# Attention and mixture-of-experts layer: q and k through DRAM, layer norm on VectorE, scores over 128 rows

## The chip, the cores and the metric

The kernel runs on one core of a Trainium2 chip. The metric is the device time of one execution in microseconds. Before the change three runs took 2416.14, 2411.37 and 2415.31 us, median 2415.31. Engines are named as in the profile: PE (TensorE), PEld (its weight loads), ACT (ScalarE), DVE (VectorE), POOL (GpSimd), SP (SyncE, which here only issues transfers).

## The reference

The input x has 8 batches of 1024 tokens of 512 numbers. The output is x plus two branches of xn = layernorm(x):

```python
xn = (x - mean) / sqrt(var + 1e-5)
q, k, v = (xn @ W.T + b).reshape(b, 16, 1024, 32)        # a plain reshape: head h is tokens 64 h .. 64 h + 63
scores = where(i - 128 <= j < i + 128, q @ k.T, 0) * 32 ** -0.5
out = softmax(scores) @ v                                # the zeros outside the band take part in the softmax
top1 = argmax(xn @ w_router); gate = its softmax probability
expert e takes its first 320 tokens: y = (silu(t @ w_gate[e]) * (t @ w_up[e])) @ w_down[e]
return x + attention + gate * y                          # tokens over the capacity get no y
```

## The kernel before, in words

The first part (to about 1640 us) is the attention and the routing, the second (32 experts) is not touched by the change. The first part runs in 32 *quarters* of 256 tokens, which are four heads of one batch. A quarter is eight *steps* T = 0 to 7, one for each tile of 128 queries of every head. While the scores and probabilities of quarter q are worked on, quarter q+1 is projected and quarter q+2 is normalised. Each engine has its own program, written out by hand as a function for each action and a `step(s)` that calls them in a fixed order; engines and transfers meet only at semaphores. An instruction that waits holds up all that stands behind it on its engine.

*q and k.* In T = 0 to 3 PE projects (`project`, L314): for q and then k four blocks f of 128 outputs by 256 tokens, 12 fp32r matmuls each. ACT adds the bias on the way into the tile `stage` (`stage_out`, L629). POOL splits each block into a high part and a rest (`stage_split`, L1189 and L1191). In `stage` a block has 128 partitions, which are four chunks c of 32 numbers d of a head; the scores want d on the partitions and the chunks behind each other. So SP moves the 32-row pieces one by one (`move`, L1364): 8 transfers of 64 KB for half of q or k and one part or the other, into rows 0 to 31 (high) and another 32 rows (rest) of `q_land` or `ks`. A third set of 32 rows is a second copy of the high part, by one transfer within the tile (`double`, L1374). With q as (high, rest, high) and k as (high, high, rest), one product over 96 rows is the sum of three products of parts. POOL copies q_land into `qn` with the chunks innermost (`copy_q`, L1202), a fourth of the tile in each of T = 4 to 7. `scores` (L386) then takes 128 queries from qn as weights and 384 keys (256 at the ends) from ks, and waits for the copy of its own query tiles and for all transfers of ks. It runs one step ahead: the scores of the next quarter's first tile stand in T = 7.

*After the scores.* DVE masks and takes row maxima into `prob` (`masked`, L915), ACT takes exponentials (L660), PE turns them (L400), ACT and DVE bring them back as `probT` (L674, L926), PE weighs v (L417). DVE adds the bias to v in T = 5 and 6 (`v_add`, L840).

*Layer norm.* DVE takes the statistics in T = 2 (`norm_stats`, L803), POOL makes 1/sqrt by Newton steps in T = 3 (`newton_steps`, L1152 to L1158) and applies the pass over 128x512 numbers in T = 4 and 5 (`layer_norm`, L1168), then adds x + xn in T = 6 and 7 (`residual`, L1173). PE turns xn in T = 7 (L300).

*Finished rows.* When a batch's attention is over, its eight tiles of 128 rows are finished in the next steps, one tile a step: SP loads x + xn (`late_load`, L1401), POOL adds it to the attention (`late_add`, L1232), SP stores the sum twice (L1409, L1410). A late load waits for the late add of the tile before it, as both use one buffer. This falls into the last steps of a batch's fourth quarter and into the quarter behind it.

*SP's order within a step* is: `double` (T = 2 for q, T = 5 for k), `fetch_v` (T = 7), `late_load`, `move` (T = 0, 1 for q, T = 2, 3 for k), `store_v` (T = 6), the stores of xn, the loads of x (T = 0), the late stores.

Of the kernel before, what the change touches and what calls it, by code (L numbers as in the profile page):

```python
# [6 lines left out]
ALU = mybir.AluOpType  # L7
# [23 lines left out]
def build(nc, x, Wq, bq, Wk, bk, Wv, bv, w_router, w_gate, w_up, w_down, out):  # L31
# [38 lines left out]
    v_rows = nc.dram_tensor("v_rows", [TOK, E], F32, kind="Internal").ap()  # L70
    slot_table = nc.dram_tensor("slot_table", [SLOTS, 2], F32, kind="Internal").ap()
# [43 lines left out]
    with ExitStack() as ctx:  # L115
# [112 lines left out]
        s_q = [sem(f"s_q{i}") for i in range(3)]  # L228
        s_k = [[sem(f"s_k{i}{j}") for j in range(3)] for i in range(2)]
        s_v = [sem(f"s_v{i}") for i in range(2)]  # L230
        s_copy = sem("s_copy")
# [34 lines left out]
        def landing(q, which):  # L266
            return (q_land, s_q, 0, 1, 2) if which == 0 else (ks[q % 2], s_k[q % 2], 0, 2, 1)
# [11 lines left out]
        def pe_program(engine):  # L279
# [94 lines left out]
            def scores(s, g):  # L374
# [5 lines left out]
                for half in range(2):  # L380
                    w.wait_ge(s_k[q % 2][half], 128 * (q // 2 + 1))
                w.wait_ge(s_k[q % 2][2], 16 * (q // 2 + 1))
# [220 lines left out]
        def act_program(engine):  # L603
# [17 lines left out]
            def stage_out(q, which, f):  # L621
                half = f // 2
                w.wait_ge(s_proj, 2 * KT * q + KT * which + f + 1)
                w.wait_ge(s_wraw[which], 32)
                if which:
                    w.wait_ge(s_q[half], 128 * (q + 1))
                elif q:
                    w.wait_ge(s_k[(q - 1) % 2][half], 128 * ((q - 1) // 2 + 1))
                e.activation(stage[:, 1, f, :], p_proj[:, f % 2, 0:QT], ACT.Identity,  # L629
                             bias=bias[:, which, f:f + 1]).then_inc(s_pout, 1)  # L630
# [164 lines left out]
        def dve_program(engine):  # L795
# [19 lines left out]

            def weights_lo(i):
# [133 lines left out]
            def step(s):  # L950
# [102 lines left out]
            norm_scale(0)  # L1053
            weights_lo(0)
# [7 lines left out]
            norm_scale(1)  # L1062
            for t in range(TPQ):
                v_add(0, t)
# [37 lines left out]
        def pool_program(engine):  # L1102
# [58 lines left out]
            def layer_norm(tt):  # L1161
                q, j = divmod(tt, TPQ)
                w.wait_ge(s_newton, 12 * (q + 1))
                if q:
                    w.wait_ge(s_xturn, tt - TPQ + 1)
                    w.wait_ge(s_xnst[j], 16 * q)
                    w.wait_ge(s_resadd, tt - TPQ + 1)
                e.tensor_scalar(xn[:, j, :], res[:, tt % XR, :], moments[:, j, 0:1], rstd[:, j:j + 1], ALU.subtract,  # L1168
                                ALU.mult).then_inc(s_xn, 1)

# [14 lines left out]
            def stage_split(q, which, f):  # L1185
                n = 2 * KT * q + KT * which + f
                hi, lo = stage[:, 0, f, :], stage[:, 1, f, :]
# [5 lines left out]
            def copy_q(q, j):  # L1193
                for half in range(2):
                    w.wait_ge(s_q[half], 128 * (q + 1))
                w.wait_ge(s_q[2], 16 * (q + 1))
# [4 lines left out]
                dst = qn[:].rearrange("p (g t) c -> p g t c", g=QH)  # L1201
# [32 lines left out]
            def step(s):  # L1234
# [63 lines left out]
            for tt in range(TPQ):  # L1298
                layer_norm(tt)
            for tt in range(TPQ):  # L1300
                residual(tt)
            for which in range(2):
                for f in range(KT):
                    stage_split(0, which, f)
            newton_steps(1)
            for tt in range(TPQ, 2 * TPQ):
                layer_norm(tt)
# [30 lines left out]
        def sp_program(engine):  # L1338
# [16 lines left out]
            def move(q, which, half):  # L1355
                dst, landed, hi_row, lo_row, _ = landing(q, which)
                w.wait_ge(s_plo, 2 * KT * q + KT * which + 2 * half + 2)
                if which == 0:
# [3 lines left out]
                for part, row in ((0, hi_row), (1, lo_row)):  # L1362
                    for c4 in range(4):
                        e.dma_start(  # L1364
                            dst[row * D:(row + 1) * D, 8 * half + c4:8 * half + c4 + 5:4, :].bitcast(F32),
                            stage[c4 * D:(c4 + 1) * D, part, 2 * half:2 * half + 2, :],
                        ).then_inc(landed[half], 16)

            def double(q, which):
                dst, landed, hi_row, _, again = landing(q, which)  # L1370
                n = q + 1 if which == 0 else q // 2 + 1
                for half in range(2):
                    w.wait_ge(landed[half], 128 * n)
                e.dma_start(dst[again * D:(again + 1) * D, :, :].bitcast(F32),  # L1374
                            dst[hi_row * D:(hi_row + 1) * D, :, :].bitcast(F32)).then_inc(landed[2], 16)
# [36 lines left out]
            def step(s):  # L1412
                q, T = divmod(s, NT)
                ahead = q + 1 < NQ
                if ahead:
                    if T == 2:
                        double(q + 1, 0)
                    if T == 5:
                        double(q + 1, 1)
# [3 lines left out]
                if ahead:  # L1423
                    if T < 4:
                        move(q + 1, T // 2, T % 2)
# [36 lines left out]
            for half in range(2):  # L1462
                move(0, 0, half)
            double(0, 0)
            for half in range(2):
# [75 lines left out]
```

## Time and profile before

| | |
|---|---|
| profiled execution | 2414.24 us, span 2412.5 us |
| PE busy | 2281.1 us, 95% |
| DVE, ACT, POOL busy | 1608.2, 1500.4, 1576.8 us (67%, 62%, 65%) |
| chain that ended last | PE 73%, ACT 7%, SP's queue 5%, DVE 5%, POOL 4% |
| SP's queue of moves on that chain | L1364, 4% |
| q_land<-stage and ks<-stage | 512 transfers each, 64 KB |
| q_land<-q_land and ks<-ks | 32 transfers each, 512 KB |

The page gives each engine's busy time, the share of the chain of waits that ended last, and groups of instructions by line. A timeline lists instructions in order, and in brackets how long the engine had been idle before one and what ended that. "x24" are 24 instructions of one kind in a row; the duration reaches to the end of the last. PEclk is the granted clock of PE: 1.00 is the 2.4 GHz level, 0.5 the 1.2 GHz level, and a figure between them is a mean.

### The profile page before, as it was taken

Reading aid. Unit: us, or ns where it says so; the run is one execution under the profiler, and the core shown is the slowest. Engines: PE = TensorE matmul, PEld = TensorE weight load, DVE = VectorE, ACT = ScalarE, POOL = GpSimd, SP = SyncE. Lnnn points to the kernel's source line nnn. Section 1 sums busy time; section 2 is a strip of 40 time slices with the busy share of each in tenths; the row PEclk is TensorE's granted clock in tenths of the full one; section 3 lists DMA queues with packets and bytes.
Section 4 is the critical chain, followed back from the end, with each engine's and each line's share of the span. In section 5 each row is a group of like instructions: output and inputs, shape, how many; then the busy total and the mean of one; then the engine's idle time right before and its main releaser. Section 6 shows DMA issues by size and latency. Waiting matters only on the chain.

```text
span 2412.5 us, 54870 instructions
## 1 busy us (share of the span) xinstructions
PE 2281.1 (95%) x19764; PEld 2014.2 (83%) x19764; DVE 1608.2 (67%) x4247; ACT 1500.4 (62%) x4302; POOL 1576.8 (65%) x1885
## 2 busy tenths in 40 slices
PE   5999999999999999999999999978999999999998
PEld 4888878888888888888887888857889898989897
DVE  3777767777777767777777787775555555555543
ACT  2677767777777767777776776773444444444442
POOL 6566765676666766676677666626767666666663
PEclk8999999999999999999999999988999999999999
DMA  5545665665575575576566557447656565656561
GB/s 158 121 122 119 188 153 125 162 169 131 140 207 120 126 210 123 123 189 154 123 161 174 131 139 198 109 127 252 221 193 216 177 226 180 210 180 212 184 209 54
DMA packets 359119, 393.05 MB, mean 163 GB/s; under 512 B 170686, under 2 KB 236350, under 8 KB 356800
## 3 DMA queue, kind: packets, MB, share of 16 engines
q1 hardware_dynamic: 336832, 339.30, 51.4%
q0 software_dynamic: 22016, 50.24, 6.2%
q8 instruction: 158, 2.59, 0.5%
q14 instruction: 113, 0.93, 0.1%
HBM read 196.50 MB, written 105.01 MB: 125 GB/s over the span
## 4 chain that ended last, share of the span: by engine, by line
PE 73%; ACT 7%; SPq 5%; DVE 5%; POOL 4%; issue 3%; DMA 3%; POOLq 0%; ACTq 0%; DVEq 0%
PE p_proj L314 14%; PE p_score L541 9%; PE p_turn L541 9%; PE p_turn L400 8%; PE p_proj L563 7%; PE p_proj L324 6%; PE p_score L386 5%; PE p_att L417 4%; ACT prob L660 4%; SPq L1364 4%; PE p_att L563 4%; PE p_misc L366 2%; DVE prob L915 2%; PE p_misc L514 2%; PE p_misc L437 1%
## 5 line engine op out<-in xcount | busy, mean ns | idle before, releaser
L915 DVE CUSTOM_DVE_ANT_0 prob<-p_score,mask 128x384 f32<-128x384 f32 x768 | 581.1, 831 | 193.4 <-PE p_score L386 186.1
L660 ACT ACTIVATE prob<-prob,neg_max 128x384 f32<-128x384 f32 (+1 forms) x1024 | 595.1, 582 | 16.6
L400 PE MATMUL p_turn<-ident,prob 128*128 128x128 f32 x2816 | 440.9, 280 | 34.5 <-ACT prob L660 34.5
L400 PEld LDWEIGHTS p_turn<-ident,prob 128*128 128x128 f32 x2816 | 335.2, 143 | 77.1 <-ACT prob L660 43.5
L314 PE MATMUL p_proj<-xt,wt 128*128 128x256 f32 x3072 | 387.7, 282 | 8.7 <-DVE xt L833 5.7
L314 PEld LDWEIGHTS p_proj<-xt,wt 128*128 128x128 f32 x3072 | 380.0, 190 | 14.7 <-issue 13.5
L674 ACT ACTIVATE probT<-p_turn 128x512 f32<-128x512 f32 x448 | 262.7, 587 | 150.4 <-PE p_turn L400 150.4
L386 PE MATMUL p_score<-ks,qn 96*128 96x384 f32 (+1 forms) x1024 | 310.4, 379 | 35.7 <-DMA ks<-ks 23.4
L1189 POOL CAST stage<-stage 128x256 fp32r<-128x256 f32 x256 | 101.6, 397 | 365.6 <-ACT stage L629 365.1
L1202 POOL CAST qn<-q_land 96x1024 fp32r<-96x1024 f32 x128 | 258.4, 2021 | 0.0
L541 PE MATMUL p_score<-xe,wsplit 128*128 128x320 f32 x1536 | 253.9, 315 | 3.7 <-DVE hid L1032 2.3
L737 ACT ACTIVATE wsplit<-wraw 128x2048 fp32r<-128x2048 f32 x96 | 180.0, 1908 | 119.2 <-PE p_att L563 118.4
L541 PE MATMUL p_turn<-xe,wsplit 128*128 128x320 f32 x1536 | 247.0, 310 | 0.0
L541 PEld LDWEIGHTS p_score<-xe,wsplit 128*128 128x128 f32 x1536 | 232.1, 190 | 8.7 <-DVE hid L1032 2.7
L1284 POOL TENSOR_TENSOR wsplit<-wraw,wsplit 128x2048 fp32r<-128x2048 f32 x32 | 156.2, 4882 | 126.1 <-ACT wsplit L737 126.1
L541 PEld LDWEIGHTS p_turn<-xe,wsplit 128*128 128x128 f32 x1536 | 231.6, 188 | 0.0
L755 ACT ACTIVATE hparts<-hid 128x320 fp32r<-128x320 f32 x128 | 60.4, 472 | 270.3 <-DVE hid L1032 270.3
L386 PEld LDWEIGHTS p_score<-ks,qn 96*128 96x128 f32 x1024 | 162.2, 195 | 59.0 <-DVE row_max L915 19.4
L417 PE MATMUL p_att<-probT,vn 128*32 128x128 f32 x5632 | 209.9, 280 | 0.0
L1015 DVE TENSOR_TENSOR wsplit<-wraw,wsplit 128x2048 fp32r<-128x2048 f32 x64 | 149.9, 2343 | 79.6 <-ACT wsplit L737 79.6
L1191 POOL TENSOR_TENSOR stage<-stage 128x256 fp32r<-128x256 f32 x256 | 187.8, 734 | 20.5
L324 PE MATMUL p_proj<-wt,xt 128*128 128x512 f32 x768 | 191.2, 398 | 3.2 <-issue 3.2
(136 smaller groups left out, 4075.2 us busy)
## 6 DMA issues: line engine op xcount, KB each, us to landing
q_land<-stage SPq DMA_DIRECT2D x512, 64.0 KB, 2.0
ks<-stage SPq DMA_DIRECT2D x512, 64.0 KB, 2.1
wraw<-in_L_ffn_w_gate SPq DMA_DIRECT2D x32, 1024.0 KB, 5.7
wraw<-in_L_ffn_w_up SPq DMA_DIRECT2D x32, 1024.0 KB, 6.7
wraw<-in_L_ffn_w_down SPq DMA_DIRECT2D x32, 1024.0 KB, 5.1
res<-in_L_attn_x SPq DMA_DIRECT2D x64, 256.0 KB, 3.1
sum_rows<-res SPq DMA_DIRECT2D x64, 256.0 KB, 3.1
xn_rows<-xn SPq DMA_DIRECT2D x64, 256.0 KB, 3.1
```

The lines of the kernel that those rows point to most:

```text
L314: m = e.matmul(p_proj[:, r, 0:QT], wt[:, which, a, k, f * P:(f + 1) * P], xt[:, b, k, :], start=i == 0, stop=i == 3 * KT - 1)
L324: m = e.matmul(p_proj[:, t, :], xt[:, a, k, t * P:(t + 1) * P], wt[:, 2, b, k, :], start=i == 0, stop=i == 3 * KT - 1)
L386: e.matmul(p_score[:, g % 2, 0:CH * nj * TT], qn[:, row + T * TT:row + (T + 1) * TT, :].rearrange("p t c -> p (t c)"), ks[q % 2][:, :, row ...
L400: m = e.transpose(p_turn[:, n % 2, g * P:(g + 1) * P], prob[:, (s * QH + g) % SR, jj * P:(jj + 1) * P], ident[:])
L417: m = e.matmul(p_att[g * D:(g + 1) * D, col:col + P], vn[:, q % 2, first + jj, g * D:(g + 1) * D], probT[:, turn_no[s, jj] % PR, g * P:(g ...
L541: m = e.matmul(bank[:, n % 2, 0:CAP], wsplit[:, i % RS, a, k, f * P:(f + 1) * P], xe[:, x_ % 2, b, k, :], start=j == 0, stop=j == 3 * KT - 1)
L563: m = e.matmul(ybank[n % 3][0:wd, :], hparts[:, a, f, r * P:r * P + wd], wsplit[:, i % RS, b, f, :], start=j == 0, stop=j == 3 * KT - 1)
L660: a = e.activation(prob[:, slot, 0:wd], prob[:, slot, 0:wd], ACT.Exp, bias=neg_max[:, par, T, g:g + 1], scale=SCALE, accum_out=row_sum[:, ...
L674: e.activation(probT[:, n % PR, :], p_turn[:, n % 2, :], ACT.Copy).then_inc(s_turned[0], 1)
L915: e.tensor_tensor_reduce(prob[:, slot, 0:CH * wd].rearrange("p (t c) -> p c t", c=CH), p_score[:, g % 2, 0:CH * wd].rearrange("p (c t) -> ...
L1191: e.tensor_tensor(lo.bitcast(F32R), lo, hi, ALU.subtract).then_inc(s_plo, 1)
L1202: e.tensor_copy(dst[:, :, cut, :], src[:, :, cut, :]).then_inc(s_copy, 1)
```

## The change

q and k no longer go from `stage` to their places within the chip's memory. `stage` is laid out with the two parts of a block side by side. `put` writes half of q or of k, both parts, from 128 partitions to the DRAM tensor `qk_rows` (512 KB, rows of 2 KB); `get` reads a part back three times into the three sets of 32 rows (3 x 512 KB, rows of 1 KB). That is 4 puts and 6 gets a quarter. A put waits for the gets of the quarter before; ACT's `stage_out` waits for one put of the half that it overwrites.

`layer_norm` goes from POOL's program to DVE's, to the same steps T = 4 and 5, behind the masks of the step and before the copy to probT. Its waits stay the same.

`qn` and the two `ks` get 128 partitions; POOL fills them with zeros once at the start, and the scores take all 128 rows, of which 96 are written as before.

```diff
+    qk_rows = nc.dram_tensor("qk_rows", [2, E, 2, QT], F32, kind="Internal").ap()
-        qn = sb1("qn", [96, QT, CH], F32R)
-        ks = [sb1(f"ks{i}", [96, CH, QT], F32R) for i in range(2)]
-        stage = sb1("stage", [P, 2, KT, QT])
+        qn = sb1("qn", [P, QT, CH], F32R)
+        ks = [sb1(f"ks{i}", [P, CH, QT], F32R) for i in range(2)]
+        stage = sb1("stage", [P, KT, 2, QT])
         def landing(q, which):
-            return (q_land, s_q, 0, 1, 2) if which == 0 else (ks[q % 2], s_k[q % 2], 0, 2, 1)
+            return (q_land, s_q, 48 * (q + 1)) if which == 0 else (ks[q % 2], s_k[q % 2], 48 * (q // 2 + 1))
 # ACT, stage_out
                 if which:
-                    w.wait_ge(s_q[half], 128 * (q + 1))
+                    w.wait_ge(s_put[0][half], 16 * (q + 1))
                 elif q:
-                    w.wait_ge(s_k[(q - 1) % 2][half], 128 * ((q - 1) // 2 + 1))
+                    w.wait_ge(s_put[1][half], 16 * q)
 # DVE, step
+                    if T in (4, 5):
+                        layer_norm((q + 2) * TPQ + T - 4)
                 if s < NS:
                     turned(s)
 # DVE, start
             norm_scale(0)
+            for tt in range(TPQ):
+                layer_norm(tt)
             weights_lo(0)
...
             norm_scale(1)
+            for tt in range(TPQ, 2 * TPQ):
+                layer_norm(tt)
             for t in range(TPQ):
                 v_add(0, t)
 # POOL, step and start
-                    if T in (4, 5):
-                        layer_norm((q + 2) * TPQ + T - 4)
...
-            for which in range(2):
-                for f in range(KT):
-                    stage_split(0, which, f)
+            for n, whole in enumerate((qn, ks[0], ks[1])):
+                w.wait_ge(s_zero, n)
+                e.memset(whole[:].bitcast(F32), 0.0).then_inc(s_zero, 1)
+                if n < 2:
+                    for f in range(KT):
+                        stage_split(0, n, f)
             newton_steps(1)
-            for tt in range(TPQ, 2 * TPQ):
-                layer_norm(tt)
             for j in range(4):
                 copy_q(0, j)
 # SP
+            def put(q, which, half):
                 w.wait_ge(s_plo, 2 * KT * q + KT * which + 2 * half + 2)
+                if q:
+                    _, landed, n = landing(q - 1, which)
+                    w.wait_ge(landed, n)
+                e.dma_start(qk_rows[which, 2 * half * P:(2 * half + 2) * P].rearrange("(f p) a t -> p f (a t)", p=P),
+                            stage[:, 2 * half:2 * half + 2].rearrange("p f a t -> p f (a t)")).then_inc(
+                                s_put[which][half], 16)
+            def get(q, which):
+                dst, landed, _ = landing(q, which)
+                if which:
+                    w.wait_ge(s_zero, 2 + q % 2)
+                for half in range(2):
+                    w.wait_ge(s_put[which][half], 16 * (q + 1))
                 if which == 0:
                     w.wait_ge(s_copy, 4 * q)
                 elif q >= 2:
                     w.wait_ge(s_score, (q - 1) * NT * QH)
+                for row, part in enumerate(((0, 1, 0), (0, 0, 1))[which]):
+                    e.dma_start(dst[row * D:(row + 1) * D, :, :].bitcast(F32),
+                                qk_rows[which, :, part, :].rearrange("(c d) t -> d c t", d=D)).then_inc(landed, 16)
 # SP, step
                     if T == 2:
-                        double(q + 1, 0)
-                    if T == 5:
-                        double(q + 1, 1)
+                        get(q + 1, 0)
+                    if T == 4:
+                        get(q + 1, 1)
...
                     if T < 4:
-                        move(q + 1, T // 2, T % 2)
+                        put(q + 1, T // 2, T % 2)
```

## Rows read from the trace of the kernel before

**Rows 1.** The page, busy us (share of the span) and instructions.
```profile
PE 2281.1 (95%) x19764; PEld 2014.2 (83%) x19764; DVE 1608.2 (67%) x4247; ACT 1500.4 (62%) x4302; POOL 1576.8 (65%) x1885
```
**Rows 2.** Timeline of PE: start, us, instruction, [idle before]; four quarters' first projections, one wait.
```profile
115.26 3.06 PE L314 MATMUL p_proj<-xt,wt 128*128 128x256 f32 x24 [0.18 <-DVE xt L833]
...
162.79 2.96 PE L314 MATMUL p_proj<-xt,wt 128*128 128x256 f32 x24 [0.18 <-DVE xt L833]
...
257.74 2.96 PE L314 MATMUL p_proj<-xt,wt 128*128 128x256 f32 x24 [0.18 <-DVE xt L833]
...
306.23 0.77 PE L386 MATMUL p_score<-ks,qn 96*128 96x256 f32 x2 [5.08 <-DMA ks<-ks]
...
1531.89 3.06 PE L314 MATMUL p_proj<-xt,wt 128*128 128x256 f32 x24 [0.18 <-DVE xt L833]
```
**Rows 3.** Waits of the whole span: us in total, times, longest us.
```profile
PE p_score L386 <- DMA ks<-ks: 23.4, 5, 5.1
...
PE p_score L386 <- POOL qn L1202: 7.8, 2, 4.0
```
**Rows 4.** Busy us by stretch; the last three: granted clock, DMA share, GB/s.
```profile
306.00:312.00 6.00, 5.77 (x49) 5.25 (x50) 4.48 (x12) 3.67 (x13) 4.67 (x4) 0.65 1.03 338
```
**Rows 5.** Timeline of SP's queue, an ordinary quarter and one behind a batch's end.
```profile
230.98 12.42 SPq L1364 DMA_DIRECT2D ks<-stage  x16
...
282.40 7.12 SPq L1364 DMA_DIRECT2D ks<-stage  x8
...
291.19 5.07 SPq L1364 DMA_DIRECT2D ks<-stage  x8
```
**Rows 6.** Chain of waits that ended last, 296 to 304 us: start, us, what.
```profile
298.98 7.02 DMA ks<-ks
```
**Rows 7.** Timeline of POOL: the start, an ordinary quarter, one behind a batch's end.
```profile
52.64 7.49 POOL L1202 CAST qn<-q_land 96x1024 fp32r<-96x1024 f32 x4
...
239.20 2.03 POOL L1202 CAST qn<-q_land 96x1024 fp32r<-96x1024 f32 x1
...
287.22 1.28 POOL L1232 TENSOR_TENSOR ao<-ao,late 128x512 f32<-128x512 f32 x1
288.46 2.05 POOL L1202 CAST qn<-q_land 96x1024 fp32r<-96x1024 f32 x1
```
**Rows 8.** Transfers by line: count, KB each, median us to landing.
```profile
ks<-ks SPq DMA_DIRECT2D x32, 512.0 KB, 4.3
v_rows<-stage_v SPq DMA_DIRECT2D x32, 512.0 KB, 2.8
```
**Rows 9.** One line, L861: count, ns min/median/max, first and last start.
```profile
L861 DVE CAST top_f<-top_i x32: 169/169/1492, 56.8 to 1547.5; 128x2 f32<-128x2 uint32 x32
```
**Rows 10.** One line, L803: the same columns.
```profile
L803 DVE BATCH_NORM_STATS2 stats<-res x64: 660/674/698, 6.8 to 1503.4; 128x6 f32<-128x512 f32 x64
```
**Rows 11.** Timeline of DVE, steps T = 4 to 6 of an ordinary quarter.
```profile
240.65 0.67 DVE L926 COPY probT<-p_turn 128x512 f32<-128x512 f32 x1
241.77 0.84 DVE L915 CUSTOM_DVE_ANT_0 prob<-p_score,mask 128x384 f32<-128x384 f32 x1 [0.45 <-PE p_score L386]
...
250.84 0.69 DVE L840 TENSOR_TENSOR stage_v<-p_proj,bias_v 128x512 f32<-128x512 f32 x1 [1.80 <-PE p_proj L324]
```
**Rows 12.** Timeline of PE: two scores, 24 projection matmuls, and what follows.
```profile
222.96 0.60 PE L386 MATMUL p_score<-ks,qn 96*128 96x384 f32 x2
223.40 3.00 PE L314 MATMUL p_proj<-xt,wt 128*128 128x256 f32 x24
226.24 0.60 PE L400 MATMUL p_turn<-ident,prob 128*128 128x128 f32 x4
```
**Rows 13.** Timeline of PE at the start: two waits.
```profile
16.57 1.08 PE L300 MATMUL p_proj<-ident,xn 128*128 128x128 f32 x4 [1.41 <-POOL xn L1168]
...
61.45 0.21 PE L358 MATMUL p_misc<-onehot,tri 128*128 128x32 bf16 x1 [7.79 <-DVE onehot L866]
```
**Rows 14.** Timeline of POOL at the start: a fill of 384 columns.
```profile
0.93 0.42 POOL L1113 MEMSET mask<- 128x384 f32 x1
```

More of the change, by code:

```diff
@@ L227, in build @@
         s_projv, s_vadd, s_vst = sem("s_projv"), sem("s_vadd"), sem("s_vst")
-        s_q = [sem(f"s_q{i}") for i in range(3)]
-        s_k = [[sem(f"s_k{i}{j}") for j in range(3)] for i in range(2)]
+        s_q, s_k = sem("s_q"), [sem(f"s_k{i}") for i in range(2)]
+        s_put = [[sem(f"s_put{i}{j}") for j in range(2)] for i in range(2)]
         s_v = [sem(f"s_v{i}") for i in range(2)]
-        s_copy = sem("s_copy")
+        s_copy, s_zero = sem("s_copy"), sem("s_zero")
         s_logit, s_logT, s_logturn, s_route = sem("s_logit"), sem("s_logT"), sem("s_logturn"), sem("s_route")
@@ L379, in scores @@
                 w.wait_ge(s_copy, 4 * q + T // 2 + 1)
-                for half in range(2):
-                    w.wait_ge(s_k[q % 2][half], 128 * (q // 2 + 1))
-                w.wait_ge(s_k[q % 2][2], 16 * (q // 2 + 1))
+                w.wait_ge(s_k[q % 2], 48 * (q // 2 + 1))
                 w.wait_ge(s_whi, 3 * KT)
@@ L814, in norm_scale, with layer_norm @@
                                 ALU.add).then_inc(s_seed, 1)
+            def layer_norm(tt):
+                q, j = divmod(tt, TPQ)
+                w.wait_ge(s_newton, 12 * (q + 1))
+                if q:
+                    w.wait_ge(s_xturn, tt - TPQ + 1)
+                    w.wait_ge(s_xnst[j], 16 * q)
+                    w.wait_ge(s_resadd, tt - TPQ + 1)
+                e.tensor_scalar(xn[:, j, :], res[:, tt % XR, :], moments[:, j, 0:1], rstd[:, j:j + 1], ALU.subtract,
+                                ALU.mult).then_inc(s_xn, 1)
             def weights_lo(i):
@@ L1159, in newton_steps @@
                     n += 4
[L1161 to L1169, printed above, removed]
             def residual(tt):
@@ L1193, in copy_q @@
             def copy_q(q, j):
-                for half in range(2):
-                    w.wait_ge(s_q[half], 128 * (q + 1))
-                w.wait_ge(s_q[2], 16 * (q + 1))
+                w.wait_ge(s_q, 48 * (q + 1))
                 if q:
@@ L1353, in norm_out @@
                 e.dma_start(xn_rows[tt * P:(tt + 1) * P, :], xn[:, j, :]).then_inc(s_xnst[j], 16)
-            def move(q, which, half):
-                dst, landed, hi_row, lo_row, _ = landing(q, which)
+            def put(q, which, half):
                 w.wait_ge(s_plo, 2 * KT * q + KT * which + 2 * half + 2)
+                if q:
+                    _, landed, n = landing(q - 1, which)
[9 more added lines that the diff above has]
+                    w.wait_ge(s_put[which][half], 16 * (q + 1))
                 if which == 0:
@@ L1361, in move @@
                     w.wait_ge(s_score, (q - 1) * NT * QH)
[L1362 to L1375, printed above, removed]
+                for row, part in enumerate(((0, 1, 0), (0, 0, 1))[which]):
+                    e.dma_start(dst[row * D:(row + 1) * D, :, :].bitcast(F32),
+                                qk_rows[which, :, part, :].rearrange("(c d) t -> d c t", d=D)).then_inc(landed, 16)
             def store_v(q):
@@ L1461, in sp_program @@
                 load_x(tt + TPQ)
[L1462 to L1465, printed above, removed]
-                move(0, 1, half)
-            double(0, 1)
+            for which in range(2):
+                for half in range(2):
+                    put(0, which, half)
+                get(0, which)
             store_v(0)
```

9 lines of the change are left out of this document (4 added, 5 removed).

## The prediction

> **What bounds the kernel now.** First the page's busy shares: TensorE (PE) 95%, every other engine under 68% [rows 1]. So time can be won only where PE waits, and lost where something new makes it wait. Next the timeline of PE, at the first projection matmul of each quarter, gives the length of the quarters: two ordinary ones take 257.74 - 162.79 = 94.95 us, 47.475 each. From the quarter that begins at 115.26 to the one at 1531.89 there are 29: 1416.63 us, where 29 x 47.475 = 1376.78. The 39.85 us above that belong to seven quarters, one behind each end of a batch but the last [rows 2].
>
> The list of waits says where: PE waits for the scores' operands seven times, 23.4 + 7.8 = 31.2 us in all; one of them, at 306.23, is 5.08 us [rows 2, 3]. Five name the transfer ks<-ks and two POOL's copy into qn. The two I read as the same wait, for in the code this matmul asks only for the first of four copies, and POOL has that early (290.5 here, below). Behind the wait the mean granted clock is 0.65, between the 1.2 and the 2.4 GHz level, with PE idle before it [rows 4]; that is the rest of the 39.85.
>
> Why ks is late is in SP's timeline. In an ordinary quarter the sixteen moves of k are out by 243.4 (230.98 + 12.42). Behind a batch's end loads and stores of finished rows stand between them: the first eight take 282.40 to 289.52, the second eight start at 291.19 [rows 5], and the doubling is issued at 298.98. It lands 7.02 us later, at 306.0 [rows 6], and PE goes on at 306.23. Eight moves take 5.07 us, 0.634 each: the queue, not the bytes, is late.
>
> **The change, part by part.** *Transfers.* 34 a quarter become 4 puts and 6 gets: of issue 34 x 0.634 = 21.6 us become 6.3. In the quarter of rows 5: the last put of k stands behind a late load, which waits for POOL's late add, over at 287.22 + 1.28 = 288.50 [rows 7]. Load and put are issued by 289.6. A put is 512 KB from 128 rows to DRAM, as v_rows<-stage_v, which lands in 2.8 us [rows 8]: 291.8 from issue at 289.0. The two stores go out meanwhile. Three gets are issued by 291.8 + 3 x 0.634 = 293.7. For their landing the nearest row is ks<-ks, the same 512 KB into 32 rows: 4.3 us in the median [rows 8], 7.02 here [rows 6]. That is 298.0 to 300.7. PE reaches the scores at 306.23 - 5.08 = 301.15, so by either value the wait goes, and with it the slow clock: seven times, -39.85 us. Were the three gets served one after the other at 4.3 each, the last would land at 291.8 + 12.9 = 304.7 and 3.5 of the 5.08 us would stay; that is the dear end. What is late next behind a batch's end is POOL, but its first copy of q ends at 288.46 + 2.05 = 290.5 [rows 7], ten us before PE asks. In ordinary quarters PE doesn't wait for ks, and the shorter queue gives nothing. ScalarE's waits for the staging tile get shorter too (one put instead of eight moves), under PE's work: nothing.
>
> *Layer norm.* Two passes a quarter leave POOL, which is not on the path: nothing won there. On VectorE (DVE) no row shows this pass. Below stands the smallest pass, 0.169 us, above it the statistics over the same 128x512 tile, 0.674 [rows 9, 10]; I take 0.674, the same size. The first pass stands in step T=4 before the copy at 240.65, and it now waits for the last Newton operation, which is over when POOL begins its copy at 239.20: 1.4 us early. Queued behind it are the copy to probT and the next step's masks. But that copy lasts 2.03 us [rows 7], and the trace shows that such a neighbour counts: the cast of two columns that takes 0.169 us took 1.492 in its first run, at 56.8 [rows 9], where four of POOL's copies ran back to back from 52.64 to 60.13 [rows 7]. So I add a wait until 241.25, 0.6 us. In T=5 POOL has finished its next copy before the slot, 0. The sum is 0.6 + 2 x 0.674 = 1.95 us a quarter; the ends are 2 x 0.169 = 0.34 and 2 x (2.03 + 0.674) = 5.4. DVE's own idle time takes that up before PE asks: 0.45 before 241.77 and 1.80 before 250.84, 2.25 us [rows 11]. So 0 us on the path; without that cover each us costs a us in each of 30 quarters.
>
> On this the Trainium skill speaks against the change: the page "SBUF — State Buffer", section "Who interferes with whom", says that a VectorE copy or tensor_scalar in a two-port mode and a GpSimd instruction exclude each other for the whole instruction. The 1.492 us agree with it. By the same skill, "VectorE: DVE Perf Modes", section "The perf-mode tier table", this fp32 pass would run in such a mode and take, by the cycle table above it, an estimated (58 + 256)/0.96 = 327 ns instead of 0.674; the sum would be 1.25 us a quarter instead of 1.95, hidden either way.
>
> *Scores over 128 rows.* Projections over 128 rows: 24 matmuls of 256 columns in 226.24 - 223.40 = 2.84 us, 0.462 ns a column. The scores over 96 rows: two of 384 in 223.40 - 222.96 = 0.44 us, of which 768 x 0.462 = 0.355 is columns; 0.085 is left, about a weight load [rows 12]. A column costs the same at 96 and at 128 rows, so 0. Bounds: those 0.085 us gone or doubled in all 512 pairs, 43 us either way if PE were the bound throughout; I keep the row's 0.
>
> *Start.* PE's wait of 1.41 us for xn at 16.57 goes; of the 7.79 at 61.45, behind POOL's copies, a part [rows 13]. Three zero fills of 4096 columns come to POOL, at 0.42 us for 384 [rows 14] 4.5 us each; the first two lie under the projections, the third before the second Newton steps, where DVE now waits with v_add behind it. From -9.2 (both waits gone) to +9 (two fills on the path) I take -2.7: the 1.41, which surely goes, and the 1.32 that the one cast of rows 9 lost to POOL's copies (1.492 - 0.169), which now begin earlier.
>
> Sum, against the profiled execution's 2414.24 us (span 2412.5; median of the runs 2415.31): 2414.24 - 39.85 - 2.7 + 0 = 2371.7, so 2372.
>
> **The rivals.** *The gets land late* (half or more of the seven stalls stays). For: the engines' DMA share is 1.03 just behind the stall [rows 4], and the change moves more bytes. Against: 3 us of margin by the median. Price: 3.5/5.08 of 39.85 = 27.5 stay, 2399.
>
> *It doesn't do what it says*: SP is held at each late load by POOL's adds, not by its issues, and k stays as late. For: the late add at 287.22, which SP waits for [rows 7]. Against: 5 us of moves and five small issues stood between that add and the doubling. Price: only the start's 2.7, 2411.5: no change.
>
> *VectorE is overrun a little*: 0.5 us a quarter beyond the cover, 15 us of 30 quarters: 2387.
>
> *The slower side: DVE locked out at both passes.* The place is T=4 and T=5, where each pass meets a whole copy of POOL: 5.4 us against 2.25 of cover, 3.15 lost in 30 quarters = 94: 2466. It decides from 2.25 + 42.35/30 = 3.66 us a quarter on. For: the 1.492 us [rows 9]. Against: in T=5 POOL next waits for DVE itself, and in T=4 only 0.6 us of its copy are left.
>
> **How the numbers follow.** The forecast holds 0.73 (2360 to 2382: the start's bounds, and a few tenths of a us left at some batch ends), late gets 0.09, no effect 0.05, a little overrun 0.07, lock-out 0.06. Faster by over 0.2% (4.8 us, about what a measurement here can tell): 0.73 + 0.09 + 0.07 = 0.89; within it 0.05; slower 0.06. The range reaches over the little overrun toward the late gets, 2358 to 2396, and leaves out two in ten.
>
> **What would show it.** Right: seven quarters of about 47.5 us where there were 52 to 54; no PE wait for ks, and no stretch at a lower granted clock behind a batch's end; SP with ten qk_rows transfers a quarter; the same columns' price for 128x384 scores; DVE's new pass at 0.3 to 0.7 us, longer by what is left of POOL's copy in T=4. Wrong: PE waits at T=7 for the gets (late gets), quarters above 47.5 us everywhere with DVE's idle time at T=6 gone (overrun or lock-out), or the quarter that begins at 115.26 beginning later (the fills).

## The result, and the profile after

The changed kernel takes 2427.42 us (median of four runs, 2422.22 to 2429.85) against 2415.61 (2411.37 to 2416.14) for the kernel before on the same chip: 1.0048 times as long, 95% interval 1.0036 to 1.0061. It was forecast to be faster, 2372; it is slower by half a per cent. The profiled execution took 2422.22 us (span 2420.4); it was the fastest of the four, so the two profiles are 8.0 us apart where the medians are 11.8 apart.

On the page of the profile PE is about as busy as before, DVE is 99 us busier and POOL 124 us less busy [rows 1].

```profile
PE 2289.2 (95%) x19764; PEld 2008.3 (83%) x19764; DVE 1707.2 (71%) x4311; ACT 1507.0 (62%) x4302; POOL 1453.1 (60%) x1824
```

PE's timeline at the same places as in [rows 2]:

```profile
107.70 2.96 PE L315 MATMUL p_proj<-xt,wt 128*128 128x256 f32 x24 [0.18 <-DVE xt L842]
155.70 2.96 PE L315 MATMUL p_proj<-xt,wt 128*128 128x256 f32 x24 [0.18 <-DVE xt L842]
203.74 3.06 PE L315 MATMUL p_proj<-xt,wt 128*128 128x256 f32 x24 [0.18 <-DVE xt L842]
251.87 3.06 PE L315 MATMUL p_proj<-xt,wt 128*128 128x256 f32 x24 [0.18 <-DVE xt L842]
...
299.63 0.48 PE L385 MATMUL p_score<-ks,qn 128*128 128x256 f32 x2 [0.49 <-issue]
...
303.29 2.96 PE L315 MATMUL p_proj<-xt,wt 128*128 128x256 f32 x24
...
1542.83 2.96 PE L315 MATMUL p_proj<-xt,wt 128*128 128x256 f32 x24 [0.18 <-DVE xt L842]
```

Four terms are read from it. The quarter of 115.26 begins at 107.70: -7.6 us. The 29 quarters from there take 1435.1 us instead of 1416.6. Of these 22 are ordinary: most take 48.0 to 48.2 us (203.74 - 155.70 = 48.04), 0.6 longer than before, and four take 48.8 to 48.9; in sum they take 1060.8 us instead of 1044.3: +16.5. The seven long ones are still there (251.87 to 303.29 is 51.42, the others 51.8 to 55.8), in sum 374.3 us instead of 372.3: +2.0. What follows the last start is 3.0 shorter (877.6 for 880.6). Together -7.6 + 16.5 + 2.0 - 3.0 = +7.9, the difference of the two spans.

**Ordinary quarters: DVE.** DVE's timeline in steps T = 4 to 6 (compare [rows 11]), and two POOL instructions beside it:

```profile
234.14 0.86 DVE L822 TENSOR_SCALAR xn<-res,moments,rstd 128x512 f32<-128x512 f32 x1
...
237.49 1.74 DVE L946 TENSOR_TENSOR den<-n_out,e_out 128x16 f32<-128x16 f32 x1
...
241.53 0.55 DVE L822 TENSOR_SCALAR xn<-res,moments,rstd 128x512 f32<-128x512 f32 x1
...
244.96 0.69 DVE L849 TENSOR_TENSOR stage_v<-p_proj,bias_v 128x512 f32<-128x512 f32 x1 [0.71 <-PE p_proj L325]
```
```profile
232.69 2.02 POOL L1206 CAST qn<-q_land 96x1024 fp32r<-96x1024 f32 x1
...
237.18 2.01 POOL L1206 CAST qn<-q_land 96x1024 fp32r<-96x1024 f32 x1
```

The passes take 0.55 when nothing stands beside them and 0.86 behind the first copy, 1.41 in all. The rest is `den`, a product of two small tiles that the change does not touch: it takes 1.74 us for 0.19 (in the quarter of [rows 11] it ran at 243.76, as POOL's pass began). It ends with POOL's second copy, 237.18 + 2.01. That copy has moved there because the pass that filled POOL's time has left. So VectorE has 0.86 + 0.55 + 1.55 = 2.96 us more to do in a quarter.

How it reaches PE is in PE's timeline, in a line of DVE's timeline of before that [rows 11] leaves out, and in the lists of waits of the whole span, before and after:

```profile
241.73 0.39 PE L385 MATMUL p_score<-ks,qn 128*128 128x256 f32 x1 [0.27 <-DVE row_max L924]
```
```profile
244.74 0.69 DVE L840 TENSOR_TENSOR stage_v<-p_proj,bias_v 128x512 f32<-128x512 f32 x1 [0.29 <-PE p_proj L324]
```
```profile
PE p_score L386 <- DVE row_max L915: 3.7, 9, 1.7
PE p_score L385 <- DVE row_max L924: 13.7, 44, 0.8
```

From 230.4 to 244.6 DVE's timeline shows no idle time, and at 241.73, 38.0 us into the quarter, a score on PE waits for the row maxima that DVE writes behind `den`. By then the first pass and `den` have added 0.86 + 1.55 = 2.41 us. In the kernel before DVE was idle for 0.45 and 0.29 us up to that place; its 1.80 us in front of `stage_v` came only at 250.84, 40.6 us into the quarter, too late to cover this wait. The ordinary quarter ends up 0.6 us longer. The Trainium skill, "SBUF — State Buffer", section "Who interferes with whom", has the rule for `den` (a VectorE instruction with two inputs in SBUF contends with a GpSimd instruction that reads SBUF), and the trace agrees for the copies.

**Long quarters: two delays side by side.** DVE's second pass at a batch's end, POOL beside it, and SP's queue in the same quarter (timelines):

```profile
289.04 3.71 DVE L822 TENSOR_SCALAR xn<-res,moments,rstd 128x512 f32<-128x512 f32 x1
```
```profile
289.17 1.31 POOL L1236 TENSOR_TENSOR ao<-ao,late 128x512 f32<-128x512 f32 x1
290.40 2.05 POOL L1206 CAST qn<-q_land 96x1024 fp32r<-96x1024 f32 x1
```
```profile
272.25 1.38 SPq L1376 DMA_DIRECT2D q_land<-qk_rows  x3
273.67 0.49 SPq L1403 DMA_DIRECT2D late<-sum_rows  x1
274.26 0.65 SPq L1361 DMA_DIRECT2D qk_rows<-stage  x1
...
284.76 0.32 SPq L1403 DMA_DIRECT2D late<-sum_rows  x1
285.12 0.72 SPq L1361 DMA_DIRECT2D qk_rows<-stage  x1
...
288.75 1.38 SPq L1376 DMA_DIRECT2D ks<-qk_rows  x3
```

The pass stands for 3.71 us, over both POOL instructions, at each of seven batch ends; PE is delayed by it (its turn at 293.49 waits 1.03 us for probT). At the same time k's gets, issued from 288.75, land at 299.54 by their completion records, and PE's score goes on at 299.63. In all seven long quarters the score starts 0.09 us after the last of k's gets has landed, 47.7 to 49.9 us into the quarter: k's landing is the delay that ends last. Transfers to landing (the page), and the engines' share from q's gets to k's landing (granted clock, DMA share, GB/s at the end), against [rows 4] and [rows 8]:

```profile
qk_rows<-stage SPq DMA_DIRECT2D x128, 512.0 KB, 4.0
q_land<-qk_rows SPq DMA_DIRECT2D x96, 512.0 KB, 7.4
ks<-qk_rows SPq DMA_DIRECT2D x96, 512.0 KB, 7.1
```
```profile
272.00:299.60 27.60, 24.69 (x230) 20.21 (x228) 23.91 (x61) 19.26 (x63) 15.56 (x27) 0.94 0.98 241
```

In the kernel before the same view shows 0.71 from 282 to 299 (0.77 from 281 to 306.2, with the stall):

```profile
282.00:299.00 17.00, 16.04 (x162) 13.32 (x161) 13.96 (x45) 12.83 (x42) 15.39 (x24) 1.00 0.71 190
```

The 16 transfer engines are full there, where before they had room. A quarter now moves 2 MB out and 3 MB back where 3 MB were moved. By the records of single pieces, 1 KB of a get takes 87 ns in the median on one engine (188 GB/s over 16); 2 KB to or from 128 rows take 84 ns (390 GB/s).

### The profile page after: what moved, and what is told of

Its sections match the earlier page's. It is cut to its first block, busy times and chain, and to the rows that moved or that the text cites. A ratio compares the mean times of both kernels' runs of the same rounds, so it can differ in the third digit from the quotient of the medians.

```text
span 2420.4 us, 54043 instructions
## 1 busy us (share of the span) xinstructions
PE 2289.2 (95%) x19764; PEld 2008.3 (83%) x19764; DVE 1707.2 (71%) x4311; ACT 1507.0 (62%) x4302; POOL 1453.1 (60%) x1824
## 4 chain that ended last, share of the span: by engine, by line
PE 72%; DVE 15%; ACT 6%; issue 6%; POOL 1%; DMA 1%; SPq 0%; DVEq 0%; POOLq 0%; ACTq 0%
PE p_proj L315 15%; PE p_score L540 9%; PE p_turn L540 9%; PE p_turn L399 8%; PE p_proj L562 7%; DVE prob L924 7%; PE p_score L385 5%; PE p_att L416 4%; PE p_att L562 4%; PE p_proj L325 3%; ACT prob L659 3%; PE p_misc L367 2%; DVE den L946 2%; PE p_misc L513 2%; PE p_misc L337 1%
## 5 line engine op out<-in xcount | busy, mean ns | idle before, releaser
L385 PE MATMUL p_score<-ks,qn 128*128 128x384 f32 (+1 forms) x1024 | 320.2, 382 | 32.3 <-issue 16.6
L385 PEld LDWEIGHTS p_score<-ks,qn 128*128 128x128 f32 x1024 | 164.2, 193 | 67.2 <-DVE row_max L924 38.8
L1226 POOL TENSOR_TENSOR ao<-far_e,rden 128x128 f32<-128x128 f32 x256 | 94.3, 398 | 207.0 <-DVE far_e L957 207.0
```

What stands on the lines that cost most here:

```text
L385: e.matmul(p_score[:, g % 2, 0:CH * nj * TT], qn[:, row + T * TT:row + (T + 1) * TT, :].rearrange("p t c -> p (t c)"), ks[q % 2][:, :, row ...
```

## The experiments

Medians are set against the kernel before, run beside them (2416.2 to 2416.7). "Excess" is what the seven long quarters of the profiled run have above seven of its ordinary ones.

**Each part alone.** First the pass back on POOL, then the pass alone in the kernel before:

```diff
-    layer_norm((q + 2) * TPQ + T - 4)      # DVE, T in (4, 5)
+    layer_norm((q + 2) * TPQ + T - 4)      # POOL, T in (4, 5)
```

> The changed kernel with the layer norm's pass back on POOL; transfers and zeros stay. Theory L (lock): what the transfers won at the batch ends is lost because VectorE's operations between SBUF tiles wait out POOL's copies and adds (den 1.74 us for 0.18 in ordinary quarters, the second pass 3.71 for 0.55 at each of seven batch ends, with a slow clock behind it). Then here the ordinary quarters are 47.5 again (24 x 0.6 = 14 us less than the changed kernel) and the seven long ones lose most of their 38 us excess; the start gives back up to 8: 2375 to 2385. Rival D (late landings): the gets (7 to 8 us) and the late loads (up to 9.6 us from issue) land late in the fuller queue and set the long quarters whoever runs the norm: long quarters stay 51 to 56, 2412 to 2420.

Measured: 2424.73 us, ratio 1.0041 (1.0026 to 1.0057). Ordinary quarters are 47.45, as theory L said; the excess is 53 us, 13 more than before. Rival D holds at the batch ends, though the time lies above D's range. PE waits there for k, and k's gets need up to 11.2 us each. SP's queue, PE's timeline, and the view of the tile ks from 290 to 312:

```profile
294.31 1.44 SPq L1376 DMA_DIRECT2D ks<-qk_rows  x3
```
```profile
306.58 0.76 PE L385 MATMUL p_score<-ks,qn 128*128 128x256 f32 x2 [5.91 <-issue]
```
```profile
DMA to landing us min/median/max: 6.6/9.0/11.2
```

> The kernel before with only the layer norm's pass moved to VectorE; its 34 transfers and 96 rows stay. Theory L: ordinary quarters lengthen by the same 0.6 us (about 14 us in all), the batch ends lose a part of the 3.2 us of each locked second pass, because the wait for k comes after it and hides some; the start wins some of its 8 us: 2415 to 2430, slower than before. Rival D: the pass itself costs only the 0.6 us a quarter and nothing at the batch ends, and the start is won: 2418 to 2424. The decisive sign is in the trace: by L the second pass takes 3.7 us at the batch ends here too and den 1.7 in the others.

Measured: 2428.21, ratio 1.0053 (1.0036 to 1.0070). Ordinary quarters 48.08, excess 40, the third quarter begins at 110.5, 5 us earlier. The time lies in L's range, and `den` shows L's sign: it takes 48.0 us over the span for 12.4 before. L's other sign is missing: at the batch ends the second pass takes 0.54 to 3.04 us and not 3.7. The parts cost 8.5 and 12.0 us alone and 11.8 together. In the profiles the seven long quarters take 385.1 us with the transfers alone, 376.0 with the pass alone and 374.3 with both, for 372.3 before, so there the two delays do not add up. Why both together are shorter than the transfers alone was not tried; the profile of both is that of its fastest run.

**The lock moved away.** Both passes in T = 4, or POOL's second copy behind the normalization:

```diff
-    if T in (4, 5): layer_norm((q + 2) * TPQ + T - 4)
+    if T == 4:      layer_norm of both tiles                  # e3
...
-    if ahead and T >= 4: copy_q(q + 1, T - 4)                 # e4, POOL
+    if ahead and T >= 4 and T != 5: copy_q(q + 1, T - 4)
     ...
     normalize(s - 2)
+    if ahead and T == 5: copy_q(q + 1, 1)
```

> The changed kernel with both passes of the layer norm in step T=4, so that the second one is over before POOL's late add and copy begin at a batch's end; nothing else moves. Theory L: the second pass takes 0.55 us everywhere, the seven long quarters lose 3 to 5 us each (-20 to -35), ordinary quarters keep their den lock (48.0): 2392 to 2407. Rival D: the long quarters stay, since what they wait for is a landing: 2422 to 2430.

> The changed kernel with POOL's second copy of q (T=5) put behind the normalization, so that it no longer stands beside den; the passes stay where they are. Theory L: den takes 0.18 us again, ordinary quarters are 47.5 (-14 us), and at the batch ends the second pass waits only for the late add (1.3 us instead of 3.4; -2 us each, -14): 2395 to 2405. Rival D: only the ordinary quarters gain: 2411 to 2415.

Measured: e3 2432.96, ratio 1.0080 (1.0063 to 1.0096); e4 2418.12, 1.0018 (1.0007 to 1.0029). Both times lie above the ranges of both theories. In e3 the second pass takes 0.54 at the batch ends, and yet the excess is 47 us: PE, no longer late by DVE, waits for k. In e4 `den` is back at 0.15 and ordinary quarters at 47.45, so the lock is all that the ordinary quarters had lost. At a batch's end the pass waits for the late add alone (`den` still takes 1.2 to 1.7 us there), and PE waits for k. DVE's and PE's timeline of e4:

```profile
236.98 0.15 DVE L946 TENSOR_TENSOR den<-n_out,e_out 128x16 f32<-128x16 f32 x1
...
287.98 1.73 DVE L822 TENSOR_SCALAR xn<-res,moments,rstd 128x512 f32<-128x512 f32 x1
```
```profile
298.75 0.48 PE L385 MATMUL p_score<-ks,qn 128*128 128x256 f32 x2 [4.17 <-issue]
```

The excess is 50 us. Theory L is right for the ordinary quarters and wrong for the long ones. All that follows stands on e4, and asks why k is late.

**Order, or piece size.**

```diff
+    if T == 3: put(q + 1, 1, 1); get(q + 1, 1)    # e5, ahead of late_load
...
-    qk_rows [2, E, 2, QT]                         # e6: get in pieces of 4 KB
+    qk_rows [2, P, 2, KT, QT]
```

> As the kernel with the second copy behind the normalization (2418.1 us, long quarters 50 us above the ordinary ones in sum), with k's last put and its three gets put before the late load in SP's step T=3. So far the lock theory has explained the ordinary quarters alone: with the norm back on POOL the seven long ones stayed, and there k's gets were issued at 294.3 and landed at 306.5, when PE went on at 306.58. Theory Q (order): the put waits behind a late load that waits for POOL's add, and the gets behind two stores; moved ahead, the gets go out some 6 to 7 us earlier and land before PE asks: 2368 to 2380. Rival R (rate): the 16 DMA engines are full there, gets of 1.5 MB in pieces of 1 KB move at about 200 GB/s, so that an earlier issue shares the engines with q's gets and the late loads and lands only 2 to 3 us earlier: 2392 to 2405.

> As the kernel with the second copy behind the normalization (2418.1), with the DRAM tensor laid out so that a get reads and writes pieces of 4 KB instead of 1 KB (heads in another order in ks, put right in the operand's view); order of the queue unchanged. Theory R: the gets move at about twice the rate, land some 4 us earlier, and half or more of the 50 us goes: 2380 to 2396. Rival Q: the issue is what is late, and piece size does not matter much: 2410 to 2418.

> Both of the last two edits together. By either theory k lands before PE asks: long quarters within 1 us of the ordinary 47.45, 2366 to 2374. If the long quarters stay, it is neither: something else at a batch's end (VectorE's second pass behind the late add, POOL's copies) is as late as k.

> The last one with both passes of the layer norm in T=4. If the lock of the second pass beside the late add (some 1.3 us at each of seven batch ends) reaches PE once k is early, this takes 5 to 10 us off it: 2360 to 2368. If VectorE's idle time covers it, or if two passes in T=4 overrun the cover there, it is the same or up to 10 us slower: 2368 to 2380.

Measured: e5 2440.44, ratio 1.0106 (1.0082 to 1.0129); e6 2415.30, 0.9998 (0.9985 to 1.0011); e7 2437.21, 1.0096 (1.0073 to 1.0118); e8 2435.17, 1.0085 (1.0061 to 1.0110). None took away the long quarters: e6 lies in rival Q's range, the others above all of theirs. e6 has an excess of 46 us: a 4 KB piece takes 316 to 324 ns in the median, no more bytes a second than four of 1 KB. In e5 the put goes out 7 us earlier (276.93 for 284.07) and needs 10 us to land beside q's gets; SP waits for it, the late load goes out behind, POOL's late add waits for that, and a second long quarter follows each first (14 instead of 7), where PE waits for v. SP's queue, POOL's timeline and the list of waits of e5:

```profile
276.93 0.37 SPq L1363 DMA_DIRECT2D qk_rows<-stage  x1
287.23 1.39 SPq L1378 DMA_DIRECT2D ks<-qk_rows  x3
288.66 0.90 SPq L1405 DMA_DIRECT2D late<-sum_rows  x1
```
```profile
300.60 1.27 POOL L1236 TENSOR_TENSOR ao<-ao,late 128x512 f32<-128x512 f32 x1 [12.22 <-DMA late<-sum_rows]
```
```profile
PE p_att L416 <- DMA vn<-v_rows: 25.5, 7, 5.2
```

Counted from the quarter's start, the gets go out at 36.1 us for 37.0 in e4, and the late load at 37.5 for 33.0. So e5 did not try gets that are issued 6 to 7 us earlier: on full engines the put lands late, and the earlier place in the queue passes the delay on to another transfer.

**Gets over 96 rows.**

```diff
-    for row, part in enumerate(...): dst[row * D:(row + 1) * D] <- qk_rows[which, :, part]
+    for b in range(4): dst[0:96, 4 heads] <- qk_rows[which, b], outer dimension r = 3      # e9 to e11
+    dst[0:96] <- qk_rows[which], 96 rows of 16 KB, and puts of three parts                 # e13 to e15
```

> As the kernel with the second copy behind the normalization (2418.1 us, 50 us in seven long quarters), with gets that fill 96 partitions at once: DRAM keeps three parts (hi, hi, lo or hi, lo, hi), eight puts a quarter write them (3 MB instead of 2), and four gets each write 96 rows of 4 KB instead of three of 32 rows. In the traces a piece of a get into 32 rows takes 87 ns at 1 KB and 316 to 324 ns at 4 KB (190 to 210 GB/s over 16 engines), in both layouts, while 2 KB pieces into or out of 128 rows take 84 ns (390 GB/s). Theory P (partitions): 32 rows are what limits the gets; spread over 96 a 4 KB piece takes 160 to 220 ns, the gets of a quarter 8 to 11 us of the engines instead of 16.5, and k, with all that stands before it in the queue, lands 4 to 8 us earlier: 2370 to 2395. Rival R2 (bytes): reading DRAM at about 200 GB/s is the limit however it is spread; then the added MB of puts makes it 2420 to 2432.

> The same wide gets in the kernel with the layer norm's pass on POOL (2424.7, seven quarters of 54 to 55.7). Theory P: 2372 to 2395, and some 6 us above the run with the pass on VectorE, which is what the start's first quarters win by that. Rival R2: 2425 to 2440.

> Wide gets, the copy behind the normalization, and both passes in T=4. If k lands early enough for the second pass beside the late add to count, 3 to 10 us below the run with the passes in T=4 and T=5; if VectorE's idle time takes it up, the same within 3 us.

Measured: 3274.83, 3279.02 and 3276.63, 1.36 times as long. A piece of 4 KB took 160 ns in the median. That says little of 96 rows, as one in seven of e6's pieces into 32 rows took no longer than 165 ns; and a get left 4 completion records where others leave 16, and PE waited up to 36 us for scores. "DMA: Bandwidth & Descriptors" of the Trainium skill, section "Why a DMA increments its semaphore by 16 and not by 1", gives the rule: a transfer is split over the largest number of engines, up to 16, that divides the outermost dimensions of both its sides. Here the DRAM side's is 3, and 3 engines with one entry for the other 13 make the 4 records.

> The wide gets did move a 4 KB piece in 160 ns instead of 316, but a get there left only 4 completion records where others leave 16: its pieces lay on a few of the engines, so the run (3275 us) did not tell what full-width gets do. Here q and k are each fetched by one get whose 96 rows are uniform in DRAM and in the tile (16 KB each): stage's rows are put in the order (d, b) by the order of the weights' columns, and DRAM keeps three parts, written by eight puts. Base: the kernel with the second copy behind the normalization (2418.1). Theory P (32 rows limit the gets): 1.5 MB land in some 4 to 6 us instead of 8 to 11, the engines have 6 us a quarter less to do, k is there in the batch-end quarters 4 to 8 us earlier, and most of the 50 us goes: 2368 to 2392. Rival R2 (all bytes through DRAM at a batch's end are the limit): puts of 3 MB eat what the gets win: 2410 to 2425.

> The same with both passes of the layer norm in T=4. If the second pass beside the late add counts once k is early: 3 to 10 us below the run with passes in T=4 and T=5. If VectorE's idle time covers it: the same within 3 us.

> The same single gets with the layer norm's pass on POOL and the copies where the kernel before has them. Theory P: 2372 to 2396, some 6 us above the run with the pass on VectorE (the first two quarters). Rival R2: 2420 to 2432. If POOL becomes what is late behind a batch's end, long quarters stay here and go in the other two.

Measured: 2418.95, ratio 1.0007 (0.9996 to 1.0017); 2418.12, 1.0007 (0.9998 to 1.0016); 2421.68, 1.0021 (1.0011 to 1.0030). Excess 43 us in e13. With all engines a 16 KB piece took 1.1 us, some 240 GB/s, and k's get of 1.5 MB 10.1 us at the batch's end. The share of the engines is 0.96 from q's get to k's landing. The three lie in rival R2's ranges; that the puts of 3 MB ate what the gets won is R2's reading, and was not tried by itself. In e13's profile the excess is 7 us below e4's, and the third quarter begins 4.6 us later (112.83 for 108.23).

**Zeros.** 

> As the kernel with the second copy behind the normalization (2418.1), with scores that contract over 96 rows: no zeros, no fills at the start. If the 128 rows cost nothing, as the rows of before say, 2415 to 2420; if the fills stand on the start's path, 3 to 9 us less, and the quarter at 59.3 begins earlier; if the taller contraction costs in its weight loads, ordinary quarters are shorter than 47.47.

```diff
-    qn, ks0, ks1 over P rows, filled with zeros by POOL
+    qn, ks0, ks1 over 96 rows, no fill
```

Measured: 2416.73, ratio 1.0007 (0.9998 to 1.0017), against e4's 1.0018. The time lies in the range for no cost. Ordinary quarters are equal (47.5), a matmul takes 381 ns for 380 in e4. One profile shows the third quarter 3.4 us earlier; the medians cannot tell that from nothing.

**Bytes taken away.**

```diff
-    for row, part in enumerate(((0, 1, 0), (0, 0, 1))[which]):
+    for row, part in enumerate(((0, 1), (0, 0))[which]):
```

> As the kernel with the second copy behind the normalization (2418.1 us, 50 us in seven long quarters), with two gets for each of q and k instead of three: the third 32 rows stay zero, which leaves the product of q's high and k's low part out of the scores. Order, issues and puts are as they were; only 1 MB a quarter less goes through the engines, some 5.5 us of them. If full engines are what makes k late, q's gets, the late load behind them, the put behind that and k's gets each end earlier, 5 to 7 us in sum: 2375 to 2392. If it is the chain of SP's order, POOL's adds and fixed landing times, whatever the bytes: 2408 to 2416.

Measured: 2376.40, ratio 0.9839 (0.9826 to 0.9851). The time lies in the range for full engines. The excess falls from 50 to 6 us with 1 MB less a quarter; the order is the same, and POOL's copy of q, over 64 rows instead of 96, takes the same 2.03 us. PE asks at 294 and does not wait (in three of the other six long quarters it still waits 0.6 to 2.1 us). SP's queue, the view of the tile ks from 282 to 297, and PE's timeline:

```profile
284.24 0.92 SPq L1378 DMA_DIRECT2D ks<-qk_rows  x2
```
```profile
DMA to landing us min/median/max: 6.7/8.0/9.3
```
```profile
294.07 0.49 PE L385 MATMUL p_score<-ks,qn 128*128 128x256 f32 x2
```

The chain by completion records: q's gets 8.1 us (10.6 in e4), then late load, late add and put, then k's gets 9.7 (11.0), from the first issue to the last landing 23.9 us for 27.4. These 3.5 us are most of the 4.17 that e4's PE waited. The engines' share is still 0.93 (270 to 294): they are hardly less full, but done sooner. It is not the number of gets, for e13 has one in place of three, with the bytes of three, and keeps its stalls. As the run leaves a product out, it is a measurement and no version of the kernel.

**The other way round: the transfers of before.**

```diff
+    layer_norm on DVE, copy_q(q + 1, 1) behind normalize           # e17, in the kernel before
...
+    if T == 3: move(q + 1, 1, 1)       # e18: ahead of late_load
+    if T == 4: double(q + 1, 1)        # was T == 5
```

> The kernel before with its 34 transfers and 96 rows, the layer norm's pass on VectorE, and the second copy of q behind the normalization. If the lock on den was all that the pass cost, ordinary quarters are 47.45 and the start wins 7 us, long quarters are 52 to 54 as before: 2405 to 2411, faster than both kernels. If the second pass beside the late add still counts at the batch ends, 2412 to 2420.

> The last one with the second eight moves of k ahead of the late load in T=3 and k's doubling at the start of T=4, ahead of T=4's late load. The engines are not full in the kernel before (0.45 to 0.93 between 282 and 298), so here an earlier issue should give an earlier landing, some 2 to 3 us of each 5 us stall: 2388 to 2402. If the late loads that are pushed back push the next quarter, as when the gets were moved ahead: 2410 to 2430.

Measured: e17 2413.09, ratio 0.9989 (0.9980 to 0.9998), just a gain, in the range for a second pass that still counts at the batch ends; e18 2394.58, 0.9915 (0.9901 to 0.9929), faster than both kernels and in the range for an earlier landing. The excess falls from 42 to 27 us. The engines' share is 0.72 there (278 to 300), where it is 0.90 in e5 (271.5 to 300.6), and the same reordering that cost 22 us in e5 wins 18. The two differ in more than the share: in e5 the gets must wait for the put to land in DRAM, and SP waits with them. SP's queue behind the first batch's end, and the list of waits, of e18:

```profile
287.00 5.08 SPq L1366 DMA_DIRECT2D ks<-stage  x8
...
293.78 0.56 SPq L1376 DMA_DIRECT2D ks<-ks  x1
```
```profile
PE p_score L386 <- DMA ks<-ks: 18.2, 6, 4.0
```

## Why the prediction was wrong

**The step that failed** is the landing of the gets: "For their landing the nearest row is ks<-ks ... 4.3 us in the median, 7.02 here. That is 298.0 to 300.7." Counted from the quarter's first projection that is 40.3 to 43.0 us, and PE asks at 43.4. The first get went out at 36.9 instead of 34.1: a late load landed behind q's gets and held back POOL's late add, and with it the next late load and the put behind that (2.0 us), and the put took 3.6 us to land instead of 2.8. The gets landed at 47.7. They took 10.8 us from the first issue to the last landing, not 4.3 to 7.0. The two rows were prices of one transfer on engines that were not full; the change puts three of them on full engines. The dear end, "served one after the other", gave 304.7 (47.0 us into the quarter) and comes near by luck: the gets went out later, and together took less than its 12.9 us. The 1.03 of [rows 4] stood there as the argument for the rival *the gets land late*; that rival's mechanism is the right one, with all 39.85 us staying instead of 27.5. e16 shows it: with a third of the gets' bytes gone the stalls go, and the time falls from e4's 2418.12 by 41.7 us, about the 39.85 that were promised.

**The layer norm's cover** failed too. Of the 2.25 us the larger part, 1.80, stands behind the place where PE gets late. The lock was expected, but only where the pass itself stands. A pass alone took 0.55 us, between the 0.674 and the 327 ns of the prediction. The sum was 2.96 us a quarter instead of 1.95, because POOL's copy moved back onto `den`; it lengthened the 22 ordinary quarters by 16.5 us. e4 shows that nothing else was lost there: without the lock on `den` both passes are covered. At the batch ends the pass met late add and copy and took 3.71. The step "In T=5 POOL has finished its next copy before the slot" was worked out for an ordinary quarter of the old schedule, and holds there for the pass (0.55) but not for `den`. The slower rival named the right mechanism at the wrong price: 2.96 us a quarter is below its point of 3.66 (3.67, as 39.85 + 2.7 is 42.55 and not 42.35), and the time is slower only because the transfers won nothing.

**The start** was mis-sized: -2.7 forecast, -7.6 measured, and little of it by the two waits that were priced. The one for xn at 16.57 went, and PE's wait for `onehot` [rows 13] fell from 7.79 to 3.57; but a wait of 5.37 us came at 48.49, behind DVE's bias of v, which stood behind two passes that took 4.14 us beside POOL's copies. Most of the gain stands before these: PE begins to project v at 36.34 instead of 42.72 (PE's timeline, before and after).

```profile
42.72 7.38 PE L324 MATMUL p_proj<-wt,xt 128*128 128x512 f32 x24 [3.19 <-issue]
```
```profile
36.34 5.84 PE L325 MATMUL p_proj<-wt,xt 128*128 128x512 f32 x24 [2.01 <-issue]
...
48.49 1.94 PE L301 MATMUL p_proj<-ident,xn 128*128 128x128 f32 x8 [5.37 <-DVE stage_v L849]
```

Of these 6.4 us some 1.9 go with the clock: the first 48 projections took 5.91 us at a granted clock of 1.00, where they took 7.84 at 0.72. The fills took 3.5 us each, and did not hide wholly: without them, in e12, the second quarter begins at 56.87 instead of 58.30.

**The 128 rows** were right: a matmul takes 380 to 382 ns in the changed kernel, in e4 and, over 96 rows, in e12.

The four measured terms, 2414.24 - 7.6 + 16.5 + 2.0 - 3.0 = 2422.1, give the profiled execution (2422.22) because they were taken from it. In the profiles of e1 to e8 and e12 to e18 the stretch behind the last start takes 879.5 to 883.1 us; what made it 877.6 here was not tried.

## What to carry to other kernels

Before fewer, larger transfers are credited with a stall, add up the bytes and the piece times of the stretch in which they must land: a queue that is late by its issues and engines that are full look alike in the list of waits, and differ in the DMA share (0.71 and 0.98 here). Work taken off an engine lets its next instruction slide forward; look which neighbour that one then locks, in the quarters with extra work as well. In the two reorderings tried here, the one at a share of 0.72 helped (e18) and the one on full engines, with a landing to wait for in the queue, harmed (e5).

## What was not expected of the hardware

By the median piece, a transfer into 32 rows runs at some 190 to 210 GB/s in pieces of 1, 4 and 16 KB alike (87 ns; 316 to 324 ns; 1.27 us in the doublings of the kernel before), half of what 2 KB pieces over 128 rows reach. "SBUF — State Buffer" of the Trainium skill, section "Door 1: The DMA port swizzle", gives a cause and a figure: 32 partitions reach 8 of 16 ports, some 218 GB/s at most. The traces agree with the figure; no run here shows the ports. Over 96 rows it was some 240 GB/s in pieces of 16 KB; why it is not higher stays open. A locked DVE instruction shows no idle time before it: the wait stands in its own duration (3.71 us for 0.55), so it is found by the spread of a line's durations, not in the list of waits. A VectorE instruction beside POOL work is not always locked: `den`'s second half ran in 0.18 us at 243.99 while POOL's pass of 2.14 us had begun at 243.81.
